# Where the second layer's half batches and weight turns stand in a two-layer attention and expert kernel

## The edit

The first batch of inputs is loaded ahead of the others, and VectorE normalises it before its small setup work. Only the matrices of layer 0's attention and the two routers are turned ahead of the batches; the other eight groups of weights are turned in the second of the two units of maxima that stand alone, and the first unit's maxima are turned in the middle of that unit. Of the 16 groups of layer 1's expert weights (4 tiles each), 12 are turned in the last two units of attention (VectorE copies them) and 4 beside the last turns of layer 0's experts, in place of steps 13 to 15. The stretch between the layers is gone: beside the experts of batch b in layer 1 run steps 0 to 12 of batch b + 1 and then steps 13 to 25 of batch b itself, 26 steps in 22 places, with four pairs that share a place; the last batch has its own steps 13 to 25 beside it. For this the normalised rows, their transposes and the expert weights have two buffers, and GpSimd gathers layer 0's results for batch 1 ahead of the first sends of layer 1.

```diff
+        xns = (xn_st, kept[:, E * F1 // 2:E * F1 // 2 + NT * D].rearrange("p (a b) -> p a b", b=D))
+        xTs = (xT_st, kept[:, E * F1 // 2 + NT * D:E * F1 // 2 + NT * D + S])
...
+        F_GROUPS, F_TAIL, F_RING, F_PAIR = 2 * NCH // 4, 12, A_RING, 2
...
+        ROUTED = 13
+        beside_next = ((0,), (1,), (2, 3), (4,), (5, 6), (7,), (8,), (9,), (10,), (11,), (12,))
+        NEXT_AT, COMBINE_AT = 2, 20
+        beside_mine = ((13,), (14,), (15, 16), (17,), (18, 19), (20,), (21,), (22,), (23,), (24,), (25,))
+
+        def beside1(b, u):
+
+            more = b + 1 < B
+            if more and 0 <= u - NEXT_AT < len(beside_next):
+                return [(b + 1, w) for w in beside_next[u - NEXT_AT]]
+            v = u - (NEXT_AT + len(beside_next) if more else 0)
+            return [(b, w) for w in beside_mine[v]] if 0 <= v < len(beside_mine) else []
+
+        def f_beside(u):
+
+            return range(F_TAIL + 2 * (u - ROUTED), F_TAIL + 2 * (u - ROUTED) + 2) if u in (ROUTED, ROUTED + 1) else ()
...
-            for b in range(B):
-                sp.dma_start(x_sb[:, b * NT:(b + 1) * NT, :], x_view[:, b * NT:(b + 1) * NT, :]).then_inc(x_loaded, 16)
+            sp.dma_start(x_sb[:, 0:NT, :], x_view[:, 0:NT, :]).then_inc(x0_loaded, 16)
             for c, w in enumerate((Wq, Wk, Wv, Wo)):
                 sp.dma_start(mat_raw[:, c, :], w).then_inc(mats_loaded, 16)
+            for b in range(1, B):
+                sp.dma_start(x_sb[:, b * NT:(b + 1) * NT, :], x_view[:, b * NT:(b + 1) * NT, :]).then_inc(x_loaded, 16)
...
-            for b in range(B + 1):
-                if b >= 2:
-                    gather(1, b - 2, y1_stored)
-                if b < B:
-                    if b == 0:
-                        gather(0, 0, y_stored)
-                    for r in range(TOP):
-                        send(1, b, r, lambda k: xn_st[:, k, :])
+            gather(0, 0, y_stored)
+            gather(0, 1, y_stored)
+            for b in range(B):
+                for r in range(TOP):
+                    send(1, b, r, lambda k, b=b: xns[b % 2][:, k, :])
+                if b >= 1:
                     if b + 1 < B:
                         gather(0, b + 1, y_stored)
+                    gather(1, b - 1, y1_stored)
...
+            deviation(0, 0)
+            act.wait_ge(mp_steps, 1)
+            act.activation(mp_st[:, 0:4], mp_st[:, 0:4], ACT.Sqrt).then_inc(mp_roots, 1)
+            act.wait_ge(wT_ready, 1)
...
+            for i in range(N_LATE):
+                if i == NA // 2 // GH:
+                    copy_max(0, 0)
+                act.wait_ge(wT_ready, 2 + i + 1)
...
+            def turn_late(i):
+
+                if i == 0:
+                    pe.wait_ge(exp0_loaded, 32)
+                if i >= LATE_RING:
+                    pe.wait_ge(wT_copied, 3 + i - LATE_RING + 1)
+                if i == N_LATE - 1:
+                    pe.wait_ge(mp_steps, 2)
+                turn_setup(LATE_BANK + i % LATE_RING,
+                           setup_groups()[i + 1][0] if i + 1 < N_SETUP else [mp_raw[:, c, :] for c in (0, 1, 3)])
+
+            turn_setup(0, setup_groups()[0][0])
             pe.wait_ge(small_loaded, 192)
-            pe.wait_ge(wT_copied, 1)
-            pe.transpose(psum[:, 0, 0:E], wg_raw[:, :], ident[0:E, 0:E])
-            pe.transpose(psum[:, 0, E:2 * E], router_raw[:, :], ident[0:E, 0:E]).then_inc(wT_ready, 1)
-            pe.wait_ge(wT_copied, N_SETUP + 3)
+            pe.transpose(psum[:, 1, 0:E], wg_raw[:, :], ident[0:E, 0:E])
+            pe.transpose(psum[:, 1, E:2 * E], router_raw[:, :], ident[0:E, 0:E]).then_inc(wT_ready, 1)
+            pe.wait_ge(wT_copied, 3)
...
-            turn_max(0, 0)
+                    if y and j % GH == GH - 1 and j // GH < N_LATE:
+                        turn_late(j // GH)
+                    if y and j == NA // 2:
+                        turn_max(0, 0)
+            pe.wait_ge(wT_copied, 3 + N_LATE)
+
+            def turn_weights(i):
+
+                ring = F_RING if i < F_TAIL else F_PAIR
+                bank = A_BANK + i % F_RING if i < F_TAIL else 6 + i % F_PAIR
+                if i == 0:
+                    pe.wait_ge(f_loaded, 32)
+                    pe.wait_ge(amax_done, B * Z * NA)
+                if i == F_TAIL:
+                    pe.wait_ge(ranks_copied[1], 1)
+                if i not in (0, 1, 2, F_TAIL, F_TAIL + 1):
+                    pe.wait_ge(fT_copied, i - ring + 1)
+                for k, tile in enumerate(f_group(i)[0]):
+                    t = pe.transpose(psum[:, bank, k * P:(k + 1) * P], tile, ident[:, :])
+                t.then_inc(fT_ready, 1)
...
+                        if last and z >= Z - AHEAD and (z - Z + AHEAD) * KT + s < F_TAIL:
+                            turn_weights((z - Z + AHEAD) * KT + s)
...
             def layer1_step(b, u):
 
                 if u == 0:
-                    pe.wait_ge(b2_added, b * 2)
+                    if b >= 2:
+                        pe.wait_ge(b2_added, (b - 1) * 2)
...
                     experts1_step(b, u, experts)
-                    if not last:
-                        layer1_step(b + 1, u)
-                        if u == TILES:
-                            turn_rows1(b + 1, 0)
+                    for c, w in beside1(b, u):
+                        layer1_step(c, w)
+                    if not last and u == TILES:
+                        turn_rows1(b + 1, 0)
...
-                        layer1_step(0, beside + j)
+                        for w in f_beside(beside + j):
+                            turn_weights(w)
+                        if beside + j < ROUTED:
+                            layer1_step(0, beside + j)
...
-            pe.wait_ge(f_loaded, 32)
-            for u in range(U0, TILES + 2):
-                for i in f_groups(u):
-                    turn_weights(i)
-                layer1_step(0, u)
             pe.wait_ge(fT_copied, F_GROUPS)
             turn_rows1(0, 0)
             pe.wait_ge(b1_loaded, 16)
...
             normalised(0)
+            small_work()
+            dve.wait_ge(filled, 4)
...
+            def weights_out(i):
+
+                if i < F_TAIL:
+                    dve.wait_ge(fT_ready, i + 1)
+                    dve.tensor_copy(f_group(i)[1].rearrange("p a b -> p (a b)"), psum[:, A_BANK + i % F_RING, :]).then_inc(fT_copied, 1)
+                if i == F_GROUPS // 2:
+                    dve.memset(kept[:, 0:E * F1 // 2], 0.0).then_inc(b1_zeroed, 1)
...
-                    dve.wait_ge(sent[1], b * TOP * NT * 16)
+                    if b >= 2:
+                        dve.wait_ge(sent[1], (b - 1) * TOP * NT * 16)
                     link = chain(ln1_link, b * LN_LINKS + 2)
-                    layer_write(1, b, tile, link, xn1_ready)
+                    layer_write(1, b, tile, link, xn1_ready, xns[b % 2])
...
-                    if u in (21, 24) and not first:
-                        combine(1, b - 1, (u - 21) // 3)
+                    for c, w in beside1(b, u):
+                        layer1_step(c, w, route)
+                    if u in (COMBINE_AT, COMBINE_AT + 3) and not first:
+                        combine(1, b - 1, (u - COMBINE_AT) // 3)
```

More of the change, by code:

```diff
@@ L204, in two_layers @@
         ss = spare[:, 3 * D:3 * D + 2 * NT * H].rearrange("p (s n) -> p s n", s=2)
-        cw = spare[:, 6 * D:6 * D + NT * E].rearrange("p (t e) -> p t e", e=E)
+        cws = [spare[:, 6 * D + i * NT * E:6 * D + (i + 1) * NT * E].rearrange("p (t e) -> p t e", e=E) for i in range(2)]
         gst = spare[:, 7 * D:7 * D + 3]
@@ L238, in two_layers @@
         out_view = out.rearrange("b (t p) d -> p (b t) d", p=P)
-        x_loaded = sem("x_loaded")
+        x_loaded, x0_loaded = sem("x_loaded"), sem("x0_loaded")
         mats_loaded, exp0_loaded, small_loaded = sem("mats_loaded"), sem("exp0_loaded"), sem("small_loaded")
@@ L307, in two_layers @@
         N_SETUP = len(setup_groups())
-        MP_BANK = N_SETUP
         assert N_SETUP == 7
-        F_GROUPS, F_RING = 2 * NCH // 4, 6
+        N_LATE, LATE_BANK = N_SETUP, A_BANK + A_RING
+        LATE_RING = AUX_BANK - LATE_BANK
+        F_GROUPS, F_TAIL, F_RING, F_PAIR = 2 * NCH // 4, 12, A_RING, 2
         TURNS = N_GROUPS // 2
         BESIDE = TURNS - 8
[L314 to L319, removed]
+        ROUTED = 13
[10 more added lines that the diff above has]
+            return range(F_TAIL + 2 * (u - ROUTED), F_TAIL + 2 * (u - ROUTED) + 2) if u in (ROUTED, ROUTED + 1) else ()
         def f_group(i):
@@ L608, in _ @@
                 act.dma_start(dst, src).then_inc(small_loaded, 16)
[L611 to L628, removed]
             def gap_power(layer, b):
@@ L637, in deviation @@
                 act.activation(rstd[:, :], rstd[:, :], ACT.Sqrt).then_inc(std_ready[layer], 1)
+            deviation(0, 0)
+            act.wait_ge(mp_steps, 1)
+            act.activation(mp_st[:, 0:4], mp_st[:, 0:4], ACT.Sqrt).then_inc(mp_roots, 1)
+            act.wait_ge(wT_ready, 1)
```

(122 more changed lines are left out.)

3 lines of the change are left out of this document (1 added, 2 removed).

## The program it belongs to

```python
x = L0_attn_hidden_states                       # 4 x 1024 x 128, f32
xn = _layernorm(x, axis=-1)
x = x + _L0_attn_ref(xn, ...) + _L0_ffn_ref(xn, ...)    # softmax attention, 16 heads of 8; experts 128 -> 2 x 128 -> 128, SiLU
xn = _layernorm(x, axis=-1)
x = x + _L1_attn_ref(xn, ...) + _L1_ffn_ref(xn, ...)    # attention over the heads' channels: no 1024 x 1024 scores;
return x                                                # experts 128 -> 512 -> 128 with biases, GELU
```

## The kernel as it stood

| | |
|---|---|
| time, median of 3 runs | 1303.5 us (1302.38 to 1305.37) |
| the profiled execution | 1301.36 us, span 1299.5 us |
| TensorE matmuls (PE) | 1167.4 us busy, 90% of the span |
| VectorE (DVE) | 904.0 us, 70% |
| ScalarE (ACT) | 841.1 us, 65% |
| GpSimd (POOL) | 345.9 us, 27% |
| mean granted TensorE clock | 0.955 of full speed |

### Profiler output for the unedited kernel

The page is one execution under the profiler, slowest core; times in us unless marked ns, Lnnn a source line. Parts: engine busy times, 40 slices in busy tenths (PEclk is TensorE's granted clock), DMA queues, the critical chain, the costliest instruction groups (busy, mean ns, idle before and its releaser), DMA issues.

```text
span 1299.5 us, 27039 instructions
## 1 busy us (share of the span) xinstructions
PE 1167.4 (90%) x9360; PEld 568.2 (44%) x9393; DVE 904.0 (70%) x2086; ACT 841.1 (65%) x1530; POOL 345.9 (27%) x628
## 2 busy tenths in 40 slices
PE   2888999999999999999999998989889999999990
PEld 2531222222222222222222223778767777777770
DVE  3778999999999999999999950254554253644021
ACT  2422878888887888888878787334656466465440
POOL 4331010121210302112103032040724547632404
PEclk9865999999999999999999999989989999999995
DMA  9331000000100101001000311444312322321312
GB/s 321 131 129 39 8 27 28 20 24 27 43 27 3 43 28 35 16 21 43 28 2 18 111 39 42 114 126 110 111 46 61 89 66 78 92 77 49 98 34 73
DMA packets 84859, 80.37 MB, mean 62 GB/s; under 512 B 10590, under 2 KB 70294, under 8 KB 84729
## 3 DMA queue, kind: packets, MB, share of 16 engines
q1 hardware_dynamic: 75004, 61.42, 15.6%
q0 software_dynamic: 8192, 16.79, 4.4%
q10 hardware_dynamic: 1536, 0.43, 0.2%
HBM read 42.53 MB, written 35.69 MB: 60 GB/s over the span
## 4 chain that ended last, share of the span: by engine, by line
PE 54%; DVE 28%; ACT 5%; issue 5%; POOL 3%; DMA 3%; SPq 1%; POOLq 0%; DVEq 0%; ACTq 0%
DVE mpart L1399 22%; PE psum L925 11%; PE psum L959 10%; PE psum L1113 5%; PE psum L1091 5%; PE psum L898 5%; PE psum L1104 3%; PE psum L1010 3%; PE psum L1146 2%; POOL v_all L571 2%; PE psum L938 1%; PE psum L1164 1%; ACT probs L707 1%; PE psum L1094 1%; PE psum L1076 1%
## 5 line engine op out<-in xcount | busy, mean ns | idle before, releaser
L1399 DVE TENSOR_REDUCE mpart<-psum 128x1 f32<-128x512 f32 x1024 | 628.1, 683 | 17.1 <-PE psum L898 16.0
L692 ACT ACTIVATE probs<-psum 128x512 f32<-128x512 f32 x1024 | 551.9, 596 | 116.2 <-PE psum L959 109.2
L898 PE MATMUL psum<-ring 51*128 51x512 bf16 x1024 | 364.6, 399 | 27.9 <-DVE mpart L1399 18.8
L959 PE MATMUL psum<-ring 51*128 51x512 bf16 x1024 | 320.8, 384 | 5.0 <-DMA ring<-nmT 4.7
L925 PE MATMUL psum<-probs,v_all 128*9 128x256 f32 x4096 | 311.6, 382 | 0.4 <-ACT oT L680 0.4
L504 POOL TENSOR_TENSOR pool_pause<-ident 128x1 f32<-128x1 f32 x172 | 35.0, 204 | 610.4 <-DVE mx L1406 554.7
L707 ACT ACTIVATE probs<-psum 128x512 f32<-128x512 f32 x168 | 97.9, 595 | 134.8 <-PE psum L1104 82.0
L571 POOL DMA_INDIRECT v_all<-outs_dram,row_of x128 | 122.9, 960 | 177.6 <-DMA outs_dram<-probs 134.1
L898 PEld LDWEIGHTS psum<-ring 51*128 51x128 bf16 x1024 | 87.1, 93 | 154.7 <-DVE mpart L1399 151.1
L959 PEld LDWEIGHTS psum<-ring 51*128 51x128 bf16 x1024 | 67.5, 93 | 198.2 <-ACT probs L692 160.7
L925 PEld LDWEIGHTS psum<-probs,v_all 128*9 128x9 f32 x4096 | 64.4, 88 | 149.9 <-issue 98.3
(11 more groups left out here) (204 smaller groups left out, 1014.8 us busy)
## 6 DMA issues: line engine op xcount, KB each, us to landing
probs<-rows_dram SPq DMA_DIRECT2D x48, 256.0 KB, 3.0
outs_dram<-probs SPq DMA_DIRECT2D x48, 256.0 KB, 2.4
rows_dram<-ring SPq DMA_DIRECT2D x12, 512.0 KB, 6.2
qk_parts_dram<-attn SPq DMA_DIRECT2D x8, 768.0 KB, 3.6
ring<-qk_parts_dram SPq DMA_DIRECT2D x64, 96.0 KB
ring<-qk_parts_dram SPq DMA_DIRECT2D x64, 64.0 KB
x_sb<-_attn_hidden_states_dram SPq DMA_DIRECT2D x4, 512.0 KB, 7.0
ring<-qk_parts_dram SPq DMA_DIRECT2D x64, 32.0 KB
```

Source lines behind the costliest of these rows:

```text
L692: act.activation(probs[:, step % PSLOTS, h, :], psum[:, S_BANK + n % S_RING, :], ACT.Exp).then_inc(exp_done, 1)
L898: pe.matmul(psum[:, A_BANK + j % A_RING, :], ring[rows, g, 0, h % HH, q0:q0 + P], ring[rows, g, 1, h % HH, kh * BANK:(kh + 1) * BANK], sta ...
L959: pe.matmul(psum[:, S_BANK + n % S_RING, :], ring[rows, g, 1, h % HH, s * P:(s + 1) * P], ring[rows, g, 0, h % HH, half * QH:(half + 1) * ...
L1399: return dve.tensor_reduce(mpart[:, y % 2, kh, h, qt:qt + 1], psum[:, A_BANK + j % A_RING, :], AX.X, ALU.max).then_inc(amax_done, 1)
```

## On the chip

Slower: a run takes 3.3% more time than it did.

The kernel takes 1347.97 us, median of 4 runs (1345.84 to 1350.11), against 1302.94 us before (4 runs): a ratio of 1.0333, 95% interval 1.0302 to 1.0364. It is 45 us slower. The execution profiled took 1350.11 us, with a span of 1348.3 us and a mean granted clock of 0.935.

What follows compares the result with a forecast made beforehand. TensorE was taken to bound the kernel from attention on, batches and stores before, GpSimd's sends between the layers. 10.5 us gained at the start, less 2 in attention's tail and 3 between the layers, gave 1298.5 us, between 1287 and 1309.

Steps and rivals of the forecast that it cites:

- Four pairs of steps: Beside layer 1's experts: four paired steps shorten the slack of VectorE's chain, 3 us lost.
- strongest rival: Paired steps stall TensorE 3 to 4 us per batch, stores keep back half the early start: 1309 us; slower had chance 0.31.
- The start: Before the first scores: 7 us from the earlier first batch, the 4.67 us wait hidden, perhaps 1 lost; together 10.5 us gained.
- Attention's tail: Last two units of attention: 48 more weight turns on a nearly full TensorE cost 2 us.
- Layer 1's experts 9 us sooner: Between the layers: experts start at about 939 us instead of 948.25, once sends, rows and biases have landed.
- Steps 13 to 25 of a batch moved beside its experts: Layer 1: some 12 us of TensorE and 4 us of table switches lost, some 7 us back at three batch changes.

## Looking back

### Why the prediction was wrong

The prediction was 1298.5 us, 5 us faster (its terms add up to 5.5); the kernel became 45 us slower. The main cause is that steps 15 and 16 of layer 1, the root and the scaling of queries and keys, share one place beside the experts. TensorE reaches step 17, their product, one tile sooner, before VectorE has scaled its operands, waits 17.6 us in four batches (1.1 before), and runs at 1.2 GHz behind each of these waits (step 17 takes 3.48 to 3.78 us, where it took 2.05). With these two steps in places of their own the kernel took 1321.8 us instead of 1348.0, and layer 1 332.6 us instead of 360.4. Point by point:

- **Four pairs of steps, each sharing one place: 3 us lost, by forecast.** This is the step that failed. Measured, 34.0 us: with no shared place layer 1 took 326.4 us instead of 360.4, and the kernel 1316.1 us; with only steps 15 and 16 apart, 27.8 of the 34.0 us were back. The forecast saw that the slack of VectorE's chain shrinks but did not add the chain up: 1.22 (sums), 1.28 and 0.42 (ScalarE's table load and root), 0.29, 1.75 and 2.36 us (scaling) against one tile of 2.4 us for TensorE. All of these stages were in the trace of the kernel before, where step 17 started right behind a chain with a place more and already waited 0.5 us: there was no slack to spend. The forecast did name this stall as its strongest rival, at 3 to 4 us in each batch, and it was 4.4; but the rival added no slower products behind it and nothing for attention, and so ended at 1309 us. The Trainium skill ("ScalarE: Activation LUTs", What ACT_TABLE_LOAD costs) gives about 1283 ns for the load alone; the trace agrees, with 1.28 us.
- **What a wait costs was taken as the wait.** Behind TensorE's wait of 4.38 us for the scaling the next product took 3.78 us where it took 2.05 before the change, and the mean clock of layer 1 was 0.96; with steps 15 and 16 apart it was 1.00, and TensorE was busy 13.4 us less. The Trainium skill ("TensorE: Matmul & The Clock Gate", Part 1: The HAM clock gate) says that "the default state is throttled, and activity releases the throttle"; the trace agrees, with these numbers.
- **Attention's own time was taken as fixed.** The forecast had no term for it, and this is its second largest miss: the same instructions of layer 0's attention, from the first scores to the start of unit 30 of 32, took 656.7 us instead of 641.5, and the 7.9 us won ahead of it were gone. In the kernel before, every one of these units but the first has a mean granted clock of 1.00; after the change units 3 and 5 of every batch (counted from 0, eight to a batch) have 0.92 and 0.85. The windows below show the same place of the program, where unit 4 of batch 0 ends and unit 5 begins (before 229 to 238 us, after 223.5 to 232.5; columns: start:end, length, busy us of TensorE, its weight loads, VectorE, ScalarE and GpSimd, granted clock, DMA share, GB/s). First before:

```profile
229.00:232.00 3.00, 2.13 (x21) 0.52 (x20) 2.93 (x9) 2.14 (x4) 0.00 (x0) 1.00 0.00 0
232.00:235.00 3.00, 2.79 (x30) 0.67 (x27) 2.81 (x6) 1.78 (x4) 0.00 (x0) 1.00 0.00 0
235.00:238.00 3.00, 2.95 (x28) 1.01 (x28) 3.00 (x7) 2.94 (x7) 1.79 (x10) 1.00 0.00 0
```

  and after:

```profile
223.50:226.50 3.00, 2.13 (x21) 0.51 (x20) 2.93 (x9) 2.12 (x4) 0.00 (x0) 1.00 0.00 0
226.50:229.50 3.00, 2.79 (x20) 0.55 (x16) 2.22 (x4) 1.08 (x2) 0.00 (x0) 0.63 0.00 0
229.50:232.50 3.00, 3.00 (x24) 0.39 (x20) 2.26 (x5) 1.95 (x4) 1.59 (x10) 0.50 0.00 0
```

  In the first 3 us TensorE is busy for 2.13 us with 21 instructions in both, while VectorE does routing; then the clock falls to 0.50 (1.2 GHz) in one and stays at 1.00 in the other. One reduction more on VectorE ahead of attention brought such falls into the kernel before as well (651.8 us from the first scores to unit 30 instead of 641.5). So it is shown that the falls need neither this change nor another program in attention. That the place of the work in time decides is the nearest explanation, and not shown by itself: four kernels with the changed start had their first scores at 115.2 to 116.0 us and took 655.4 to 657.8 us for the stretch, and the changed kernel with a reduction more had them at 115.9 us and took 652.5. Why one execution is spared a fall and another is not stays open.
- **The start: 7 us sooner by an earlier first batch, and 3.7 us more by turning the first unit's maxima in the middle of the second unit.** The first holds in size: the first maximum came 6.6 us sooner. Its reason holds in part. The first batch's rows were turned at 21.19 us instead of 28.67; but that the stores between the batches queue behind the zeroing of the row buffers is not so. In the kernel before, all zeroing had landed by 34.7 us, and the first store was issued at 40.6; the store behind the wait of 5.89 us was issued at 58.5 us, after loads that SyncE, which issues both in turn, had issued since 50.0. Of the second part only 1.3 us came: the wait of 4.67 us before the first scores is gone, but with a group of weights turned among them four maxima take 2.97 us instead of 2.4. For the seven groups (the description of the change says eight) that makes some 4 us, an estimate, where 1 was allowed.
- **Attention's tail, where 48 weight tiles are turned in the last two units: 2 us lost, by forecast.** From unit 30 to the first SiLU 3.8 us were lost, so the direction holds and the size was low.
- **Layer 1's experts 9 us sooner, as soon as the rows that GpSimd sends to them have landed.** It holds: the sends came 9.1 us later and the first GELU 0.1 us, 9.0 us won, with TensorE idle for 11.5 us until the sent rows had landed.
- **Steps 13 to 25 of a batch moved beside its experts: 16 us for TensorE and table switches, 7 us back where one batch follows another.** The first holds: with no shared places the last batch took 73.8 us instead of 58.7, 15.1 more. The second was too large. Before the change TensorE waited 3.1 us in all at the changes of batch; with no shared places it still waited 2.8 us, and the first three batches took 84.4, 84.1 and 84.1 us, against 84.6, 84.2 and 84.1. In the kernel that was timed this wait is gone, which is at most those 3.1 us.

With steps 13 to 25 of batch 0 back between the layers, the kernel took 1322.6 us, with layer 1 at its old 311.2 us but the first GELU 23.4 us later: alone these steps leave TensorE waiting up to 8.27 us, at a mean clock of 0.67. With them moved and no place shared it took 1316.1 us, 6.5 us less. So moving the half batch is not the loss; the places that its steps were given are. Even so that kernel is 11 us slower than the one before, measured beside it at 1305.1 us: its attention took 657.8 us from the first scores to unit 30.

### What to carry to other kernels

Before two steps share a place, add up the chain between the engines from the product that starts it to the product that needs it, table loads among it, and compare it with the work that the waiting engine has left in between; a wait of 0.5 us in the old kernel says that this slack is already zero. Price a wait of TensorE as the wait and the slow products behind it. And when a change moves a long, tightly balanced stretch in time, look at the granted clock of that stretch, although its program is the same.

### What the runs showed of the hardware

In attention, TensorE's clock fell to 1.2 GHz in one kernel and not in the other behind the same short waits (in the stretch shown above, 0.66 us put down to ScalarE and then 0.21 us for VectorE in both), at mean clocks of 0.96 and 0.99 over some 650 us. One reduction ahead of it was enough to bring falls into the kernel before (mean clock 0.97). The falls keep their units over several batches: 3 and 5 in all four batches of the changed kernel, at 0.92 and 0.85, with the batches 174.1 to 175.3 us apart, where they were 170.6 to 170.7 us apart with no falls. The Trainium skill ("TensorE: Matmul & The Clock Gate", Part 1: The HAM clock gate) calls the gate's watch on activity free-running, not reset when a kernel starts, which would make such falls a matter of timing; that the watch is free-running is shown by no run here.
